# The order of SyncE's transfers within an attention slot, and one query/key projection unit in each of four slots

## The diff under test

SyncE now waits at the start of each slot until TensorE has filled the PSUM buffer of unit 1 of that slot; all of the slot's transfers follow that. `load_rows` moves ahead of the `xres` transfers and loses its own wait. The four query/key projection units go to unit 1 of slots 2, 3, 4 and 5, and the four value projections to (2, 6), (3, 6), (5, 5) and (6, 2). The statistics of the next batch's rows, 20 steps, are spread over units 5 to 11 of slot 0 instead of 0 to 11.

```diff
-        OUTPUT_AT, SHIFTED_AT = 3, 9
+        OUTPUT_AT, SHIFTED_AT, FIRST_NORM_AT = 3, 9, 5
         X_TURNED_AT = {(1, 4): 0, (1, 8): 1, (3, 4): 2, (3, 8): 3}
-        SPLIT_AT = {(2, 1): 0, (2, 4): 1, (4, 1): 2, (4, 4): 3}
-        V_AT = {(3, 1): 0, (3, 6): 1, (5, 2): 2, (5, 5): 3}
+        SPLIT_AT = {(2, 1): 0, (3, 1): 1, (4, 1): 2, (5, 1): 3}
+        V_AT = {(2, 6): 0, (3, 6): 1, (5, 5): 2, (6, 2): 3}
...
                 def slot(b, s, before, behind):
                     flags = before, behind
+                    hold(s_filled, Use(b, flags, s, "exp", 1).filled)
                     if behind and s == 0:
                         hold(s_xn, (b + 1) * NT)
                         load_x(b + 1)
+                    if s < PAIRS - 2 or behind:
+                        b2, s2 = (b, s + 2) if s < PAIRS - 2 else (b + 1, s + 2 - PAIRS)
+                        if s == PAIRS - 2:
+                            for n in range(2):
+                                hold(s_split[n], (b + 2) * 2 * 48)
+                        load_rows(b2, s2)
                     if before and s == 5:
                         hold(s_x2, b * NT)
                         sp.dma_start(x2_rows[b - 1], xres[:]).then_inc(s_x2out, 16)
...
-                    if s < PAIRS - 2 or behind:
-                        b2, s2 = (b, s + 2) if s < PAIRS - 2 else (b + 1, s + 2 - PAIRS)
-                        if s == PAIRS - 2:
-                            for n in range(2):
-                                hold(s_split[n], (b + 2) * 2 * 48)
-                        hold(s_filled, uses_before_slot("pe", b, flags, max(s - 1, 0)))
-                        load_rows(b2, s2)
...
-                                hold(s_dve, Use(b, flags, 5, "v", 3).taken)
+                                hold(s_dve, Use(b, flags, 6, "v", 3).taken)
...
-                        if s == 0:
-                            for i in range(u * FIRST_STEPS // STEPS, (u + 1) * FIRST_STEPS // STEPS):
+                        if s == 0 and u >= FIRST_NORM_AT:
+                            steps = STEPS - FIRST_NORM_AT
+                            for i in range((u - FIRST_NORM_AT) * FIRST_STEPS // steps,
+                                           (u - FIRST_NORM_AT + 1) * FIRST_STEPS // steps):
                                 first_norm_step(b + 1, i)
```

## What the kernel has to compute

```python
def reference(x, qkv_w, qkv_b, out_w, out_b, router_scale, router_w, gating_w, linear_w, per_expert_scale):
    # attention on _layernorm(x)
    qkv = (x @ qkv_w + qkv_b).reshape(b, s, 3, h, hd)          # 8, 1024, 3, 16, 16
    q, k, v = (qkv[:, :, 0], qkv[:, :, 1], qkv[:, :, 2])
    logits = jnp.where(causal_mask, -jnp.inf, jnp.einsum('bqhd,bkhd->bhqk', q, k)) * scale
    att = jax.nn.softmax(logits, axis=-1)
    x = x + jnp.einsum('bhqk,bkhd->bqhd', att, v).reshape(b, s, d) @ out_w + out_b
    # routed feed-forward on _layernorm(x): top 2 of 8 experts, weights renormalised
    gate0 = jnp.einsum('bld,ehd->bleh', x, gating_w[:, 0])
    gate1 = jnp.einsum('bld,ehd->bleh', x, gating_w[:, 1])
    act = jax.nn.gelu(gate0) * gate1
    return x + jnp.einsum('bleh,ehd,ble->bld', act, linear_w, combine)
```

## The kernel as it stood

| what | before |
|---|---|
| median of three runs | 2896.07 us |
| span of the profiled execution | 2892.4 us |
| TensorE busy, whole span | 2517.9 us (87%) |
| VectorE, ScalarE busy | 1271.6 us (44%), 947.0 us (33%) |
| mean granted TensorE clock | 0.899 of full speed |
| TensorE idle before L1195 for `shift_rows` transfers | 64.7 us |
| TensorE idle before L1182 for VectorE's maxima (L786) | 74.8 us |
| one batch's slots 2 and 4 | 34.90 us at clock 0.90, 36.40 us at 0.91 |
| the same batch's slots 3 and 5 | 26.60 us at clock 1.00, 27.10 us at 0.94 |

### Its profile

How to read it: one execution, slowest core, us unless ns; L and a number is a source line. 1 busy time by engine, 2 the same in 40 slices (tenths; PEclk the granted TensorE clock), 3 DMA queues, 4 the chain that set the end, 5 groups by cost and what they waited for, 6 DMA issues and landing times. The chain is left out here.

```text
span 2892.4 us, 46257 instructions
## 1 busy us (share of the span) xinstructions
PE 2517.9 (87%) x13728; PEld 1494.9 (52%) x13729; DVE 1271.6 (44%) x2618; ACT 947.0 (33%) x1474; POOL 635.0 (22%) x960
## 2 busy tenths in 40 slices
PE   4788998988899889789988889886599999999994
PEld 2445554555555545455554545554366666666662
DVE  4545654555465565465546545564212122221211
ACT  1234433343343343234334334442122222222221
POOL 0011211221132122013113212314322222222221
PEclk9799997798799889879979977997799999999997
DMA  3323123122213212312221322214222222222225
GB/s 135 75 67 92 35 88 99 33 91 78 68 56 117 64 42 89 115 29 87 91 52 50 103 85 83 56 47 159 69 44 45 45 46 46 46 46 44 45 46 138
DMA packets 122987, 205.73 MB, mean 71 GB/s; under 512 B 13424, under 2 KB 80624, under 8 KB 121904
## 3 DMA queue, kind: packets, MB, share of 16 engines
q1 hardware_dynamic: 94592, 163.12, 19.2%
q0 software_dynamic: 25824, 35.01, 7.2%
q10 hardware_dynamic: 2384, 5.24, 0.6%
HBM read 107.50 MB, written 103.16 MB: 73 GB/s over the span
## 5 line engine op out<-in xcount | busy, mean ns | idle before, releaser
L627 ACT ACTIVATE shared<-ring 128x1024 f32<-128x1024 f32 (+3 forms) x768 | 613.1, 811 | 1016.3 <-PE ring L1195 765.5
L786 DVE TENSOR_REDUCE maxima<-ring 128x2 f32<-128x1024 f32 (+3 forms) x768 | 706.8, 953 | 508.2 <-PE ring L1182 377.5
L1182 PE MATMUL ring<-KT,QT 96*128 96x512 f32 (+3 forms) x1536 | 515.0, 435 | 111.6 <-DVE maxima L786 74.8
L1195 PE MATMUL ring<-QT,KT 100*128 100x512 f32 (+3 forms) x1536 | 516.8, 426 | 79.3 <-DMA QT<-shift_rows 64.7
L532 POOL TENSOR_SCALAR_AFFINE_SELECT shared<-shared 128x256 f32<-128x256 f32 x512 | 209.5, 412 | 1512.4 <-ACT shared L627 1467.8
L1480 PE MATMUL ring<-shared,xT 128*128 x1088 | 513.7, 595 | 1.2 <-DVE work L1437 0.7
L1233 PE MATMUL OB<-shared,V 128*32 128x256 f32 (+2 forms) x4864 | 429.8, 419 | 15.4 <-POOL shared L532 10.8
L1182 PEld LDWEIGHTS ring<-KT,QT 96*128 96x128 f32 x1536 | 278.5, 213 | 266.0 <-DVE maxima L786 136.1
L1195 PEld LDWEIGHTS ring<-QT,KT 100*128 100x128 f32 x1536 | 275.1, 216 | 177.0 <-issue 86.6
L1382 POOL DMA_INDIRECT sums<-rows x136 | 211.4, 1554 | 596.1 <-DVE rows L1444 574.3
L1437 DVE TENSOR_TENSOR work<-work,ring 128x512 f32<-128x512 f32 x136 | 93.6, 688 | 472.7 <-PE ring L1480 472.7
(11 more groups left out here) (149 smaller groups left out, 1605.0 us busy)
## 6 DMA issues: line engine op xcount, KB each, us to landing
split_qk<-shared SPq DMA_DIRECT2D x96, 512.0 KB, 3.7
QT<-split_qk SPq DMA_DIRECT2D x64, 384.0 KB, 4.8
KT<-split_qk SPq DMA_DIRECT2D x128, 192.0 KB, 5.3
rows<-routed SPq DMA_DIRECT2D x136, 129.0 KB, 2.0
xin<-x SPq DMA_DIRECT2D x16, 512.0 KB, 9.4
shared<-x SPq DMA_DIRECT2D x8, 1024.0 KB, 6.2
sums<-shared SPq DMA_DIRECT2D x8, 1024.0 KB, 8.0
shared<-gate_w SPq DMA_DIRECT2D x4, 1024.0 KB, 4.9
```

The source lines that it names most:

```text
L627: act.activation(probs[kt % 3][:, :, lo:hi], scores_pair(use.bank, hi - lo), ACT.Exp, scale=float(HD) ** -0.5).then_inc(s_act, 1)
L786: dve.tensor_reduce(maxima[:, :, qt, piece], scores, AX.X, ALU.max).then_inc(s_dve, 1)
L1182: last = pe.matmul(use.bank[:, j * 512:j * 512 + n], QT[par][0:ROWS, qt * P:(qt + 1) * P], KT[par][j][0:ROWS, lo:hi], start=True, stop=not ...
L1195: last = pe.matmul(use.bank[:, j * 512:j * 512 + hi - lo], KT[par][j][0:SCORED, kt * P:(kt + 1) * P], QT[par][0:SCORED, lo:hi], start=True ...
```

## Forecast, written ahead of the run

TensorE was taken to bound the attention stage, waiting at slot ends for the small shift_rows transfer. From 2896 us, 55 (waits), 49 (clock) and 7 (projections) were subtracted to give 2785 us, between 2735 and 2855 us.

## Measured

Faster: a run takes 3.4% less time than it did.

The kernel after takes 2795.89 us against 2896.24 us (medians of four runs each): a ratio of 0.9655, with a 95% interval of 0.9630 to 0.9681. The profiled execution has a span of 2790.1 us, so the span fell by 102.3 us. The expert stage is as long as before (from the last eviction of shift rows to the end of the span 936 and 935 us); the gain lies in the attention stage.

What follows compares the result with a forecast made beforehand.

Steps and rivals of the forecast that it cites:

- main reason: Attention stage: at slot ends TensorE waits for the small shift_rows transfer amid large transfers; beginning these after unit 1 shortens the end.
- the two places it named: Ends of slots 5 and 7, where large loads are issued around the small transfer; slots behind at clock 0.71 and 0.78.
- The waits, 55 us forecast: TensorE's waits for shift_rows, 64.7 us by the page: 55 us of them taken away.
- The clock, 49 us forecast: Slot 6 at about 0.85 saves some 5 us, slot 0 about 2: 7 us in each of seven full batches.
- The failed step: the end of slot 7: Row loads beginning at 789.83 us make TensorE wait in the same way as at slot 5's end.
- The projections, 7 us forecast: Slots 2 and 4 lose a unit each, 3 and 5 gain one; VectorE stalls beside them spread out: 7 us gain.
- The statistics, said to lie off TensorE's path: Slot 0: later loads of x may hold the statistics briefly, off TensorE's path; no size given.
- strongest way to slower: Slot 0's x load holds VectorE, 4 us a batch; four projection slots at clock 0.90, another 4: 2952 us; slower 0.06.

## Looking back

### Why the prediction was right, and where it missed

The forecast was 2785 us, between 2735 and 2855, and the kernel took 2795.89 us. Its main reason held; one of the two places it named was wrong, and one term was nothing. That the sum came so near is in part luck: TensorE's idle time fell by 16 us less than the 55 forecast, its busy time by 14 us more than the 49.

**The main cause.** TensorE waited at slot ends for the 16 KB transfer that puts the shift rows into `QT`, because SyncE had begun megabytes of other transfers at the same time; behind the wait TensorE ran at a lower clock. The forecast said so, and the runs show it: with the new order and the moved statistics, and the projections where they were, the kernel took 2790.93 us against 2888.32 us, a ratio of 0.9676, where the whole change has 0.9655 with an overlapping interval; the statistics moved alone gave no gain (2886.06 us). With the transfers of slots 6 and 7 alone put behind unit 1 of their slots, it took 2831.34 us: 57 of those 97 us lie at the end of slot 5, where the load of `xres`, two sets of rows and the load of x stood around the small transfer, and in slot 6 behind it, which went from 36.55 to 27.16 us a batch.

**The waits, 55 us forecast.** They fell by 60.1 us, from 64.7 to 4.6 us. In the whole change TensorE's idle time fell by only 39.2 us, since other waits took a part over: those of the output projection for VectorE's split of the unit just ahead of it grew from 21.6 to 32.4 us, as a batch now has three such pairs and not two; those of the shifted scores for VectorE's maxima grew from 3.6 to 14.9 us.

**The clock, 49 us forecast: the size was near, one of its places was not.** TensorE's busy time for the same matmuls fell by 63.1 us, and by 48.9 us with the new order and the projections where they were (2517.9 to 2469.0). The 5 us a batch of slot 6 came: with the transfers of slots 6 and 7 alone put behind unit 1, its TensorE time went from 29.61 to 24.96 us and its clock from 0.78 to 0.98, where the forecast had taken 0.71 to 0.85. The Trainium skill's page "TensorE: Matmul & The Clock Gate", section "HAM oscillation — how this bites in real kernels", tells the same of a matmul kernel whose waits for transfers put it at the half clock again and again.

**The failed step: the end of slot 7.** The forecast read the row loads issued at 789.83 us as a second place where TensorE waits for the small transfer "in the same way", and gave slot 0 some 2 us of clock. No such wait was there. The small transfer was issued at 788.33 us, and the DMA view of the kernel before from 788.3 to 790.5 us has all its 36 packets (q10) and none of SyncE's queue q1: it had moved before the first packet of the row loads.

```profile
q8 instruction: 1, 0.02, 3.5%
q10 hardware_dynamic: 36, 0.02, 2.7%
q14 instruction: 1, 0.01, 1.3%
```

TensorE's timeline shows 2.82 us of idle time before 792.98 us that nothing released, at the end of the batch loop, and after the change 2.94 us at the same place. Slot 0 kept its low clock (0.82 before, 0.80 after in the mean of the six middle batches) and its TensorE time (24.81 and 25.44 us). It did lose 1.9 us a batch (30.71 to 28.85 us), but as idle time: TensorE's waits for VectorE's maxima in it fell from 3.2 to 0.8 us a batch. So the 2 us forecast for slot 0 came by luck. The second place was the end of slot 4, where stores of projections, the store of `xres` and row loads ran: with the new order and the projections where they were, slot 5 fell from 31.01 to 26.44 us. So the total came out by another pair of slots than the one named. A count of the waits by place in TensorE's timeline would have shown it: before the change those over 0.8 us stand at the ends of slots 4 and 5 in each of the six middle batches, and at the ends of a slot 6 and a slot 7 in the last of these alone (2.07 and 2.64 us).

**The projections, 7 us forecast.** They gave nothing on top. Moved alone they saved 21 us (2866.97 against 2888.32 us, 0.9925), by ending the wait at the end of slot 4, which the order ends too; slots 2 and 3 together took 61.15 us before and 61.14 us after. With the new order a batch took 229.33 us where the projections stayed and 229.93 us where they moved too: 2.4 us less of TensorE's busy time, 3.0 us more of its idle time. The forecast had counted on VectorE's stalls spreading out; TensorE's waits for VectorE's split grew, as said above.

**The statistics, said to lie off TensorE's path.** Moved alone they left 2886.06 against 2888.32 us, a ratio of 0.9991 (0.9976 to 1.0007): so it is. Of the strongest way to slower nothing appeared: VectorE has no wait for the later x load in the trace after, and the load landed a median 4.4 us after its issue, where it had taken 9.4 us; the four slots with a projection ran at 0.92 to 0.99 in the mean, not at 0.90.

### What to carry to other kernels

Look for the small transfer that the next stage waits for, and see what the DMA engines carry in the microseconds around it: a queue of its own didn't keep TensorE from waiting up to 8.2 us for 16 KB beside megabytes of another queue, and one semaphore wait that put two slots' transfers behind the small ones was worth 57 us. Where the small transfer has moved before the large ones start, as at the end of slot 7, there is no such wait to take away. Count the price of such a wait twice, once as idle time and once as slower matmuls behind it (4.7 and 4.65 us in slot 6). Before adding up two parts of a change, ask whether they cure the same wait, as the order and the spread of the projections did here, and read a wait's releaser at each place, not from the group's sum.

### What was not expected of the hardware

At the end of the batch loop TensorE, and before the change VectorE too, sit idle for nothing that the profile names. VectorE's timeline there, before and then after:

```profile
791.58 0.17 DVE L938 TENSOR_SCALAR token<-token 128x8 f32<-128x8 f32 x1
796.46 2.36 DVE L786 TENSOR_REDUCE maxima<-ring 128x2 f32<-128x1024 f32 x2 [4.71 <-issue]
```

```profile
757.05 0.17 DVE L938 TENSOR_SCALAR token<-token 128x8 f32<-128x8 f32 x1
760.24 2.36 DVE L786 TENSOR_REDUCE maxima<-ring 128x2 f32<-128x1024 f32 x2 [3.02 <-PE ring L1184]
```

TensorE at the same two places:

```profile
792.98 1.50 PE L1182 MATMUL ring<-KT,QT 96*128 96x512 f32 x4 [2.82 <-issue]
...
797.74 2.35 PE L1182 MATMUL ring<-KT,QT 96*128 96x512 f32 x4 [1.82 <-DVE maxima L786]
```

```profile
758.59 2.07 PE L1184 MATMUL ring<-KT,QT 96*128 96x512 f32 x4 [2.94 <-issue]
```

The DMA view of the kernel after from 753 to 761 us names what moves there beside the small transfer:

```profile
q8 instruction: 2, 0.03, 2.0%
q14 instruction: 5, 0.04, 1.9%
```

Before, VectorE sat still for 4.71 us and then held TensorE for 1.82 us; after, with the row loads gone from this place, it was ready before TensorE. Such waits of VectorE came to 20.7 us in four places before. In the two kernels that move these row loads they were 3.6 us in one place (the whole change) and none (the new order with the projections left); in the kernels with row loads still at the loop's end 20.3 us in four (the transfers of slots 6 and 7 alone put behind unit 1), 16.4 us in three (the projections alone moved) and 25.8 us in five (the statistics alone moved). That fits slot 0's 1.9 us a batch, but no run moved these row loads alone, so the cause is argued and not shown. The Trainium skill's page "Runtime: NRT & Kernel Launch", section "Instruction fetch mechanics", says that a taken branch to instructions that are not at hand waits for a DMA fetch of its target. The instruction packets in this stretch fit that, and in this case's traces VectorE's waits are short where no rows are loaded beside them; that the idle time is this fetch no run here shows.

As far as the traces tell, slot 0's low clock goes with the loop's end and not with a transfer. Of the six middle batches the first is reached without a turn of the loop: there slot 0 took 23.44 us at clock 1.00 before the change and 22.28 us at 1.00 after. In the five batches behind a turn it took 31.8 to 32.8 us at 0.79 before, and 29.6 to 30.9 us at 0.72 to 0.78 after. By this difference a turn of the loop costs up to some 8 us a batch in both kernels. That is an estimate: no run left the turn out, and VectorE is busy some 3.3 us longer in slot 0 of the second middle batch than of the first (20.73 against 17.43 us before). Slot 7 ran at 0.68 to 0.71 in the mean of every kernel measured, with only 0.6 to 1.5 us of TensorE idle time in it. In the kernel before, from 759.5 to 776.6 us, TensorE was busy 17.10 of 17.10 us at clock 0.50, and in the 10.50 us ahead of that busy 10.10 us at 1.00: the clock fell there without a wait. What holds it down stays open.
